# Self-attention: queries and keys kept as two fp16 halves from the staging buffer on, each score as three fp16 products

**Profiler page.** The page is one execution under the profiler, slowest core; times in us unless marked ns, Lnnn a source line. Parts: engine busy times, 40 slices in busy tenths (PEclk is TensorE's granted clock), DMA queues, the critical chain, the costliest instruction groups (busy, mean ns, idle before and its releaser), DMA issues. The chain is left out here.

```text
span 1839.3 us, 46841 instructions
## 1 busy us (share of the span) xinstructions
PE 1571.2 (85%) x17582; PEld 1201.0 (65%) x17582; DVE 1386.0 (75%) x3391; ACT 1294.0 (70%) x3156; POOL 942.3 (51%) x711
## 2 busy tenths in 40 slices
PE   3799999999999999999999999955888877975049
PEld 2567677677776776776767767634777765864048
DVE  4778788787787787787877877635898754698876
ACT  2677877778778778787787787734888854686443
POOL 1456666566566666565665666634666630032620
PEclk7899999999999999999999999966999977998569
DMA  4489899898989989899889898954777853355533
GB/s 180 98 182 179 188 190 182 193 184 181 195 174 186 191 179 188 181 179 192 185 177 202 171 189 180 184 123 131 150 155 168 167 109 112 125 183 184 182 115 127
DMA packets 641392, 309.89 MB, mean 168 GB/s; under 512 B 580496, under 2 KB 593808, under 8 KB 640784
## 3 DMA queue, kind: packets, MB, share of 16 engines
q1 hardware_dynamic: 641168, 306.90, 75.9%
HBM read 50.69 MB, written 33.55 MB: 46 GB/s over the span
## 5 line engine op out<-in xcount | busy, mean ns | idle before, releaser
L895 POOL TENSOR_TENSOR PH<-Pr,PH 128x896 f16<-128x896 f32 x256 | 483.7, 1889 | 121.7 <-ACT PH L718 121.6
L821 ACT ACTIVATE Pr<-ps,nmax 128x256 f32<-128x256 f32 (+2 forms) x1536 | 453.3, 404 | 102.1 <-DVE nmax L1092 101.4
L651 PE MATMUL ps<-QK 96*128 96x512 f32 (+2 forms) x1536 | 501.2, 443 | 23.1 <-ACT Pr L821 21.6
L876 POOL TENSOR_TENSOR st<-rot 128x512 f32<-128x512 f32 (+1 forms) x208 | 211.9, 1019 | 326.8 <-DVE rot L1009 326.8
L651 PEld LDWEIGHTS ps<-QK 96*128 96x128 f32 x1536 | 215.3, 194 | 119.0 <-issue 87.0
L718 ACT ACTIVATE PH<-Pr 128x896 f16<-128x896 f32 x256 | 243.3, 950 | 41.4 <-DMA PT<-PH 27.9
L1088 DVE TENSOR_REDUCE nmax<-ps 128x2 f32<-128x512 f32 x256 | 174.8, 683 | 52.9 <-PE ps L651 52.8
L679 PE MATMUL ps<-V_upper,PT 128*128 128x33 f16 x2048 | 168.8, 178 | 18.7 <-DMA PT<-PH 18.5
L679 PEld LDWEIGHTS ps<-V_upper,PT 128*128 128x128 f16 x2048 | 162.2, 97 | 28.2 <-issue 23.6
L682 PE MATMUL ps<-V_upper,PT 128*128 128x33 f16 x2048 | 168.5, 178 | 0.0
L680 PE MATMUL ps<-V_lower,PT 128*128 128x32 f16 x2048 | 168.5, 177 | 0.0
(11 more groups left out here) (309 smaller groups left out, 4597.1 us busy)
## 6 DMA issues: line engine op xcount, KB each, us to landing
QK<-st SPq DMA_DIRECT2D x768, 104.0 KB, 2.2
u_scratch<-ubuf SPq DMA_DIRECT2D x16, 768.0 KB, 3.8
ubuf<-u_scratch SPq DMA_DIRECT2D x16, 768.0 KB, 4.2
PT<-PH SPq DMA_TRANSPOSE x288, 4.3
xin<-in_x SPq DMA_DIRECT2D x16, 256.0 KB, 3.6
x_residual<-in_x SPq DMA_DIRECT2D x16, 256.0 KB, 3.4
x_scratch<-x_residual SPq DMA_DIRECT2D x16, 256.0 KB, 2.7
x<-x_scratch SPq DMA_DIRECT2D x16, 256.0 KB, 3.1
```

The source lines that it names most:

```text
L651: return pe.matmul(out, left, right, start=start, stop=stop, skip_group_check=True)
L821: m = act.activation(out, src, ACT.Exp, bias=nmax[:, h % 2, c:c + 1])
L876: pool.tensor_tensor(out, first, second, ALU.add).then_inc(s_rot.sem, 1)
L895: pool.tensor_tensor(both[:, 1, :], Pr[:, h % 2, :], both[:, 0, :], ALU.subtract)\
```

**Old kernel.**

| | before |
|---|---|
| median of three runs | 1845.99 us (1841.25 to 1848.31) |
| profiled execution, its own time | 1841.07 us |
| its span in the profile | 1839.3 us |
| PE busy | 1571.2 us (85%) |
| DVE busy | 1386.0 us (75%) |
| ACT busy | 1294.0 us (70%) |
| POOL busy | 942.3 us (51%) |
| DMA queue q1 | 75.9% of 16 engines' span, 306.90 MB |
| ACT upper half of probabilities, 128x896, x256 | 950 ns each |
| DVE maxima of 128x512 (128x256), x256 each | 683 (413) ns each |
| issue to landing, `QK<-st` x768, 104 KB | median 2.2 us |
| issue to landing, `PT<-PH` transposes x288 | median 4.3 us |

**Reference program.**

```python
q  = concat(nq @ w_dq_nope, rope(nq @ w_dq_rope))        # 16 heads, 32 + 64 wide
k1 = concat(ckv @ w_dk_nope, rope(x @ w_krope) / 16)     # all tokens; rope part shared by the heads
ks = sel @ w_selk, its last 64 roped                     # 64 chosen tokens
kw = x @ w_wink, its last 64 roped                       # all tokens
a1 = attn(q, k1, v1, causal); a2 = attn(q, ks, vs); a3 = attn(q, kw, vw, causal)
x  = x + concat_heads(g0 * a1 + g1 * a2 + g2 * a3) @ w_proj
rope(x1, x2) = (x1 * cos - x2 * sin, x1 * sin + x2 * cos)
```

**Modification.**

`st` and `QK` get a dimension for two fp16 halves (upper and lower) in place of fp32; their bytes are the same. Each fp32 score product becomes three fp16 products. ScalarE now makes upper halves, VectorE the lower halves of the unrotated parts, and GpSimd adds the rotary products in place and later subtracts ScalarE's upper half for the lower one. The group's DMAs stand one slot later, behind that slot's transpose. The statistics and the norm of the next row move from the last slot of the period before (and slot 0) to slots 0 and 1.

```diff
-        st = sb("st", [P, 2, PARTS, HCOLS])
-        QK = sb("QK", [DK, 2, GROUP, HCOLS])
+        sel1, sel2 = [junk[:, i, P:T].rearrange("p (a k) -> p a k", a=2) for i in range(TT)]
+        st = sb("st", [P, 2, PARTS, 2, HCOLS], FP16)
+        QK = sb("QK", [DK, 2, GROUP, 2, HCOLS], FP16)
...
+        def rope_steps(h, prev, cur, nxt):
+            n = (h - 1) % HEADS
+            for off, step in [(1 if n >= NEXT_ROW_TASKS else 0, TASK[n])] + PE_STEPS.get(n, []):
+                if h == 0:
+                    off -= 1
+                if (step == "krope" or isinstance(step, tuple) and step[1] != 1) and {-1: prev, 0: cur, 1: nxt}[off]:
+                    yield off, step
...
             def group(r, g):
                 s_s.wait_ge(sp, r, GROUP * (g - 1), 1 if g < 2 else 0)
-                s_rot.wait_ge(sp, r, 1 + 3 * (g + 1))
-                s_copy.wait_ge(sp, r, 3 * (g + 1))
+                s_rl.wait_ge(sp, r, 1 + 3 * (g + 1))
+                s_nl.wait_ge(sp, r, 2 * (g + 1))
                 for j in range(GROUP):
                     for part in range(PARTS):
-                        sp.dma_start(QK[PART * part:PART * (part + 1), g % 2, j, :],
-                                     st[PART * j:PART * (j + 1), g % 2, part, :])\
+                        sp.dma_start(QK[PART * part:PART * (part + 1), g % 2, j, :, :],
+                                     st[PART * j:PART * (j + 1), g % 2, part, :, :])\
                             .then_inc(s_group[g % 2].sem, 16)
...
                 for h in range(HEADS):
-                    if h == 0 and cur:
-                        group(c, 1)
-                    if h == 4 and cur:
-                        group(c, 2)
-                    if h == 8 and cur:
-                        group(c, 3)
-                    if h == 12 and nxt:
-                        group(c + 1, 0)
                     if h == 0 and prev:
                         transpose(c - 1, HEADS - 1)
                     if h and cur:
                         transpose(c, h - 1)
+                    if h == 1 and cur:
+                        group(c, 1)
+                    if h == 5 and cur:
+                        group(c, 2)
+                    if h == 9 and cur:
+                        group(c, 3)
+                    if h == 13 and nxt:
+                        group(c + 1, 0)
...
-                add(S[:, 0:4 * P], q1, qk[:, KC0:KC0 + 4 * P], start=True)
+                def three(out, q, k, start=False):
+                    add(out, upper[:, q], upper[:, k], start=start)
+                    add(out, upper[:, q], lower[:, k])
+                    add(out, lower[:, q], upper[:, k])
+
+                three(S[:, 0:4 * P], q1, slice(KC0, KC0 + 4 * P), start=True)
                 add(S[:, 2 * P:4 * P], identb[:, :], maskb[:, :], stop=True)
-                add(S[:, 4 * P:4 * P + KEEP], q1, qk[:, SC0:SC0 + KEEP], start=True)
-                add(S[:, 4 * P + KEEP:7 * P], q0, qk[:, SC0:SC0 + KEEP + 2 * P])
+                three(S[:, 4 * P:4 * P + KEEP], q1, slice(SC0, SC0 + KEEP), start=True)
+                three(S[:, 4 * P + KEEP:7 * P], q0, slice(SC0, SC0 + KEEP + 2 * P))
...
 ScalarE
-                    act.activation(keys(st[:, gg, 0, :], BASE), by_tile(halves[:, 0, :]), ACT.Copy, scale=1.0 / WSCALE)
-                    copy(keys(st[:, gg, 0, :], WIN), by_tile(halves[:, 1, :]), s_copy, scale=1.0 / WSCALE)
+                    copy(st[:, gg, 0, 0, KC0:KC0 + 4 * P], bank, s_copy, scale=1.0 / WSCALE)
...
+            def rope_upper(r, step):
+                k = nth_product(step)
+                s_rot.wait_ge(act, r, k + 1)
+                if step == "krope":
+                    s_group[0].wait_ge(act, r, 0)
+                elif step[1] == 0:
+                    s_group[step[0] % 2].wait_ge(act, r, GDMA * (step[0] // 2))
+                copy(rope_halves(step, 0), rope_sums(r, step), s_ru)
...
+                    for off, step in rope_steps(h, prev, cur, nxt):
+                        rope_upper(c + off, step)
...
-                    if h == (1 if c < 0 else 0) and nxt:
+                    if h == 1 and nxt:
                         norm(c + 1, 1 - par)
...
 GpSimd
-                pool.tensor_tensor(out, first, second, ALU.add).then_inc(s_rot.sem, 1)
+                first, second = rope_products(r, step)
+                pool.tensor_tensor(first, first, second, ALU.add).then_inc(s_rot.sem, 1)
+
+            def rope_lower(r, step):
+                s_ru.wait_ge(pool, r, nth_product(step) + 1)
+                pool.tensor_tensor(rope_halves(step, 1), rope_sums(r, step), rope_halves(step, 0), ALU.subtract)\
+                    .then_inc(s_rl.sem, 1)
...
+                    for off, step in rope_steps(h, prev, cur, nxt):
+                        rope_lower(c + off, step)
...
-                    if h == 0 and c < 0:
-                        inverse_root(0, 5, rstd[:, :], vareps[:, :], TT, s_ln, s_root)
-                    if h == HEADS - 1 and c + 2 < B:
-                        s_xn.wait_ge(pool, c + 1, 4)
-                        inverse_root(c + 2, 5, rstd[:, :], vareps[:, :], TT, s_ln, s_root)
+                    if h == 0 and nxt:
+                        inverse_root(c + 1, 5, rstd[:, :], vareps[:, :], TT, s_ln, s_root)
...
 VectorE
-                s_rot.wait_ge(dve, r, max(k - 1, 0))
+                s_rl.wait_ge(dve, r, k - 1 if step == (0, 2) else k - 2)
...
+            def nope_lowers(r, g, n):
+                bank = step_bank(r, (g, n))
+                upper, lower = st[:, g % 2, 0, 0, :], st[:, g % 2, 0, 1, :]
+                s_copy.wait_ge(dve, r, 3 * g + {1: 1, 3: 3}[n])
+                if n == 1:
+                    at, end = KC0, KC0 + 4 * P
+                    dve.scalar_tensor_tensor(lower[:, at:end], bank, 1.0 / WSCALE, upper[:, at:end],
+                                             ALU.mult, ALU.subtract).then_inc(s_nl.sem, 1)
+                if n == 3:
+                    dve.scalar_tensor_tensor(lower[:, QC:QC + T], bank[:, 0:T], DK ** -0.5 / WSCALE, upper[:, QC:QC + T],
+                                             ALU.mult, ALU.subtract)
+                    dve.scalar_tensor_tensor(lower[:, SC0:SC0 + KEEP], bank[:, T:T + KEEP], 1.0 / WSCALE,
+                                             upper[:, SC0:SC0 + KEEP], ALU.mult, ALU.subtract).then_inc(s_nl.sem, 1)
...
-                    if c < 0 and h == 0:
-                        statistics(0)
-                    if c + 2 < B and h == HEADS - 1:
-                        statistics(c + 2)
+                    if nxt and h == 0:
+                        statistics(c + 1)
```

More of the change, by code:

```diff
@@ L209, in self_attention @@
                  "PT": PT[:, :, :, :].rearrange("p a b c -> p (a b c)").bitcast(F32),
-                 "st0": st[:, 0, :, :].rearrange("p a b -> p (a b)"),
-                 "st1": st[:, 1, :, :].rearrange("p a b -> p (a b)")}
+                 "st0": st[:, 0, :, :, :].rearrange("p a b c -> p (a b c)").bitcast(F32),
+                 "st1": st[:, 1, :, :, :].rearrange("p a b c -> p (a b c)").bitcast(F32)}
         to_halve = []
@@ L264, in self_attention @@
         s_mul = signal("rope_products", 1 + GROUPS * 3)
-        s_rot = signal("rope_done", 1 + GROUPS * 3, first=1)
-        s_copy = signal("nope_copied", GROUPS * 3)
+        s_rot = signal("rope_summed", 1 + GROUPS * 3)
+        s_ru = signal("rope_upper", 1 + GROUPS * 3)
+        s_rl = signal("rope_lower", 1 + GROUPS * 3, first=1)
+        s_copy = signal("nope_upper", GROUPS * 3)
+        s_nl = signal("nope_lower", GROUPS * 2)
         s_group = [signal("even_group", 2 * GDMA, first=1), signal("odd_group", 2 * GDMA, first=1)]
@@ L349, in bank_read @@
                 if n in (1, 3):
-                    s_copy.wait_ge(eng, r, 3 * g + {1: 1, 3: 3}[n])
+                    s_nl.wait_ge(eng, r, 2 * g + {1: 1, 3: 2}[n])
         def periods(eng, period):
@@ L393, in by_tile, with rope_halves, rope_products, rope_sums @@
             return cols.rearrange("p (u k) -> p u k", u=TT)
+        def rope_steps(h, prev, cur, nxt):
[5 more added lines that the diff above has]
+                    yield off, step
+        def rope_halves(step, half):
+            if step == "krope":
+                return st[:, 0, 1:3, half, KC0:KC0 + 4 * P].rearrange("p n (u a k) -> p n u a k", u=TT, a=2)[:, :, :, BASE, :]
+            g, n = step
+            if n == 0:
+                return st[:, g % 2, 1:3, half, KC0:KC0 + 4 * P].rearrange("p n (u a k) -> p n u a k", u=TT, a=2)[:, :, :, WIN, :]
+            at, width = {2: (QC, T), 3: (SC0, KEEP)}[n]
+            return st[:, g % 2, 1:3, half, at:at + width]
+        def rope_products(r, step):
+            if isinstance(step, tuple) and step[1] == 3:
+                return sel1[:, :, :], sel2[:, :, :]
+            n = r * (1 + 2 * GROUPS) + (0 if step == "krope" else 1 + 2 * step[0] + step[1] // 2)
+            return rot1[:, n % 2, :, :], rot2[:, n % 2, :, :]
+        def rope_sums(r, step):
```

(63 more changed lines are left out.)

**Effect.** The edit cost 10.4% of the run time.

| | before | after |
|---|---|---|
| median of four runs | 1847.15 us (1841.25 to 1854.79) | 2038.14 us (2032.52 to 2042.46) |
| ratio, with its 95% interval | | 1.104 (1.101 to 1.108) |
| profiled execution, its span | 1839.3 us | 2040.7 us |
| granted TensorE clock, mean of the span | 0.929 | 0.865 |
| PE, DVE, ACT, POOL busy | 1571.2, 1386.0, 1294.0, 942.3 us | 1584.4, 1472.3, 1384.4, 1128.9 us |

A forecast was written before the change was run, and what follows sets the result against it. TensorE set the pace at 4.51 us a slot; of 123 us saved not all is kept, as four resources come near 4 us and DMA waits appear. Slot 4.28 us, 58 us less in all: 1788 us, range 1735 to 1848.

The forecast's parts named there:

- TensorE set the pace: Self-attention, 700 to 1000 us: TensorE busy 291.02 of 300 us, VectorE 236.80, ScalarE 234.72, GpSimd 183.58; DMA engines at 0.91.
- The saving per head: One head's scores on TensorE: 1.85 us falls to 1.37 us, about 0.48 us less a slot.
- half of this saving: Over 256 heads: 123 us saved if TensorE stayed the only limit; with four resources near 4 us, 58 us kept.
- the moved norm costs little: Next row's norm, moved in the change: should cost little; no size given.
- The costs of the added work: Added a slot: GpSimd 0.8 us, ScalarE about 0.4, VectorE 0.33, bringing them to some 3.6, 3.9 and 3.9.
- the price of the later DMAs: Group's DMAs behind the transpose: TensorE waits expected; together with the other terms the slot is put at 4.28 us.
- This slack: Time for the group's DMAs before slot 16's scores: two slots, 9.0 us before, 8.6 after, against 8.85 us they took.
- way to the other side: Late group makes TensorE wait 2.5 us at each of 64 groups, 160 us, about 1880 us; chance of slower 0.12.

**Why the prediction was wrong.**

The main cause of the outcome (1847.15 to 2038.14 us) is the later place of the group's twelve DMAs in SyncE's queue. Moving them there alone, in the fp32 kernel, took it to 2061.27 us, ratio 1.117; standing half way there it took 1917.73 us, ratio 1.041. In the changed kernel, issuing them ahead of the slot's transpose took it from 2038.14 to 1944.46 us, and putting them back in their old place, with the order of work on ScalarE and GpSimd changed to allow it, to 1918.84 us. So the place explains the larger part of the 191 us; what explains the rest is not settled (below).

- That TensorE set the pace before was right: busy 291.02 of 300 us.
- The saving per head was right in size: the forecast had the scores go from 1.85 us to 1.37 us. At the full clock, from the first of them at 736.37 us to the next work behind the last at 737.74 us, they took 1.37 us. The Trainium skill, "TensorE: Matmul & The Clock Gate", section "Back-to-back issue gap", gives columns over 2.4 GHz plus 2.5 ns for the spacing of isolated matmuls, 216 ns for 512 columns; that formula gives the 0.22 us between starts in the trace before. For a stream of weight loads and matmuls, which these are, the same section puts 512 columns at about 131 ns; this trace differs, and the measured 0.22 us decides.
- The forecast kept about half of this saving, 58 of 123 us, and that was wrong. With the DMAs ahead of the slot's transpose, one score product in place of three took the kernel from 1944.46 only to 1938.08 us: TensorE's columns had stopped to matter.
- That the moved norm costs little was right: moved alone in the fp32 kernel it gave 1836.91 us, ratio 0.996.
- The costs of the added work were about right and beside the point. A subtraction of 512 columns on GpSimd took 1157 ns, 1.27 us forecast, and ScalarE, VectorE and GpSimd were busy 3.9, 3.9 and 3.5 us a slot, 3.9, 3.9 and 3.6 forecast (the busy times of 700 to 1000 us over its 57 slots). With all added subtractions cut to two columns, in the kernel with the DMAs ahead of the transpose, the time fell by 19 us of 1944.
- The step that failed is the price of the later DMAs. The forecast counted two slots, 8.6 us, for the group's DMAs between the end of the lower half and the scores that need them, against 8.85 us to issue them, and said: "This slack is gone, and I expect waits of TensorE there. Together I put the slot at 4.28 us." The waits were seen, and priced as if a group could be late once and the next one start on time. But the next group stands behind a transpose, which stands behind the lower half, the exponentials and the scores of the head that had just waited. So a wait moves all that follows, and the question was not the slack but the length of this closed loop over the slots in it: 9.7 us from scores to lower half, 1.6 to the transpose issued, 8.56 to issue twelve DMAs and 1.8 to land, 21.67 us over four slots. That is 5.4 us a slot; the mean was 5.26 against 4.51 before, and 0.75 us times 256 is 192 us. The forecast also left out the transpose's issue and the last landing, 3.4 us together.
- The forecast's way to the other side (a wait of 2.5 us at each of 64 groups, less the 123 us saved, 1880 us) named the right wait, and was still too low. The wait was 190.6 us over 64 groups, 3.0 us each, and it was wrong to set the whole saving against it: the fp32 kernel with the DMAs at the same late place took 2061.27 us, so only 23 us of the 123 were left, net of the added work, and with one score product in place of three TensorE's wait for the group grew from 41.0 to 73.5 us. Most of the waits also brought the granted clock down: the scores of a head at 747.84 us, after 3.26 us of idling, ran at 0.50 (1.2 GHz), where those at 736.37 us ran at 1.00. TensorE's busy time rose from 1571.2 to 1584.4 us though its scores take less time at the full clock. Part of this lies in the loop itself, an estimated 1.3 us in the turn of 21.67 us above. The Trainium skill, same page, section "HAM oscillation — how this bites in real kernels", describes a kernel whose DMA wait in each tile throttles the engine so that every tile starts slow; the trace after agrees for 21 of the 27 waits for a group between 400 and 1000 us, which a clock of 0.50 to 0.58 followed.

What stays open is the rest, some 70 to 80 us. With the group in its old place and the order on ScalarE and GpSimd changed to allow it, TensorE had no wait for the group left and the kernel still took 1918.84 us, ratio 1.042. TensorE's waits add up to 72 us in 600 there, against 17 us before. The waits that grew name new hand-overs of the change (ScalarE for GpSimd's rotary sum 82.6 us in 600, VectorE for ScalarE's upper half of the unrotated parts 51.7 us, TensorE for VectorE's lower half 25.0 us) and TensorE's wait for the exponentials (26.4 us, 11.0 before). But the first of these came nearly all with my reordering (2.4 us without it), and no run takes all of them away, so that they make the rest is not shown. The losses do not add up either: with the late place the changed kernel has ratio 1.104 and the fp32 kernel 1.117, half way 1.056 and 1.041, at the old place 1.042 and 1.

**What to carry to other kernels.**

When a transfer moves in an in-order queue, look for the closed loop that it is part of: add up the latencies once around, from work to its inputs for the next turn, and divide by the iterations that the queue's order allows in it; if that is above the present pace, the time follows the loop whatever the engines save. Moving a transfer one iteration later takes an iteration out of the divisor. And before more work is put on a wait's engine, see which of its instructions are in the loop: when ScalarE took the slot's projection bank ahead of the exponentials, to shorten waits elsewhere, the kernel became 22 us slower, and ScalarE waited 62.9 us of 600 there for VectorE (a second wait was removed in the same run).

**What the runs showed of the hardware.**

Issuing is not free for SyncE: twelve DMAs of 104 KB each kept its queue for 8.56 us, some 0.7 us each, and one transpose for 1.48 us, while a single one of these copies landed in a median of 2.3 us. The Trainium skill, "DMA: Bandwidth & Descriptors", section "Issuing engines are not separate DMA queues", says that the sequencer's time to initiate a DMA is usually small relative to the DMA itself; for these transfers it was 0.7 us against 2.3 us from issue to landing, not a small part, and the issue time of the twelve was the longest single term after the compute part of the loop.

A granted clock of 1.2 GHz after most waits of TensorE for a group was not in the forecast either: the nine score matmuls and two mask matmuls of a head, which start within 1.26 us from 736.37 us on, needed 2.43 us from 747.84 us on. With less work on TensorE (one score product, the DMAs ahead of the transpose) the mean clock was lower still, 0.84 between 700 and 1000 us against 0.91 with three products at the same place.
